# Tables for register loads, each placed at a multiple of sixteen words

**Trace summary.** How to read it: one execution, slowest core, us unless ns; L and a number is a source line. 1 busy time by engine, 2 the same in 40 slices (tenths; PEclk the granted TensorE clock), 3 DMA queues, 4 the chain that set the end, 5 groups by cost and what they waited for, 6 DMA issues and landing times.

```text
span 4916.9 us, 72958 instructions
## 1 busy us (share of the span) xinstructions
PE 3727.3 (76%) x19701; PEld 2951.3 (60%) x19715; DVE 1444.1 (29%) x4770; ACT 1109.5 (23%) x2169; POOL 2402.4 (49%) x2482
## 2 busy tenths in 40 slices
PE   5500077689999989877777656879997999889996
PEld 4500066569477689655554445655555888778885
DVE  8500087560000000254442433431233222122222
ACT  3200026600000000013453564007441111111111
POOL 0777787774000000077772656750003777557774
PEclk8555589899999989755555555558895555555555
DMA  3300024629878888412334332135571222322222
GB/s 138 71 2 2 2 81 155 219 83 306 276 232 266 294 311 284 165 45 54 72 75 86 88 87 66 26 55 201 193 241 36 54 52 52 36 49 53 53 52 30
DMA packets 439576, 570.54 MB, mean 116 GB/s; under 512 B 262443, under 2 KB 286652, under 8 KB 433820
## 3 DMA queue, kind: packets, MB, share of 16 engines
q1 hardware_dynamic: 358588, 472.40, 30.4%
q0 software_dynamic: 79712, 82.19, 9.6%
q10 hardware_dynamic: 1152, 14.48, 0.7%
HBM read 440.99 MB, written 127.84 MB: 116 GB/s over the span
## 4 chain that ended last, share of the span: by engine, by line
PE 38%; POOL 33%; issue 14%; DVE 5%; ACT 5%; DMA 3%; DVEq 1%; ACTq 1%; POOLq 0%; SPq 0%
POOL arena L662 26%; PE ps L796 11%; POOL records_p L620 8%; PE ps L872 6%; PE ps L820 5%; PE ps L758 4%; PE ps L921 2%; PE ps L901 2%; PE ps L1012 2%; DMA arena<-adj 1%; DVE arena L1542 1%; ACT arena L1186 1%; PE ps L923 1%; ACT ps L1190 1%; PE ps L1066 1%
## 5 line engine op out<-in xcount | busy, mean ns | idle before, releaser
L662 POOL DMA_INDIRECT arena<-table,arena x1664 | 1581.3, 950 | 1092.4 <-DMA table<-arena 542.0
L901 PE MATMUL ps<-arena 128*128 128x64 f32 x3328 | 790.2, 426 | 239.4 <-ACT arena L1233 114.1
L901 PEld LDWEIGHTS ps<-arena 128*128 128x128 f32 x3328 | 733.1, 329 | 323.2 <-issue 311.5
L758 PE MATMUL ps<-arena 128*128 128x256 f32 x1456 | 358.4, 404 | 507.7 <-DVE arena L1542 434.4
L758 PEld LDWEIGHTS ps<-arena 128*128 128x128 f32 x1456 | 286.6, 201 | 580.5 <-issue 540.0
L796 PE MATMUL ps<-arena 128*128 x5000 | 571.2, 278 | 20.7 <-DMA arena<-adj 20.6
L796 PEld LDWEIGHTS ps<-arena 128*128 128x128 f32 x5000 | 568.7, 194 | 24.1 <-DMA arena<-adj 13.4
L651 POOL DMA_DIRECT2D table<-arena x10 | 5.5, 551 | 1008.7 <-DVE arena L1672 921.3
L620 POOL DMA_INDIRECT records_p<-arena,slot_p x391 | 379.5, 970 | 233.8 <-issue 123.1
L641 POOL DMA_INDIRECT records_d<-arena,slot_d x391 | 427.3, 1093 | 121.1 <-issue 118.0
L921 PE MATMUL ps<-arena 128*128 128x256 bf16 x728 | 285.2, 392 | 181.6 <-ACT ps L1190 106.7
(11 more groups left out here) (273 smaller groups left out, 3715.5 us busy)
## 6 DMA issues: line engine op xcount, KB each, us to landing
arena<-adj SPq DMA_DIRECT2D x750, 320.0 KB, 3.5
adj<-arena SPq DMA_DIRECT2D x25, 1600.0 KB
arena<-cnt_s SPq DMA_DIRECT2D x50, 800.0 KB, 4.5
arena<-cnt_d SPq DMA_DIRECT2D x50, 800.0 KB, 4.4
arena<-table,arena POOLq DMA_INDIRECT x1664
arena<-records_d SPq DMA_DIRECT2D x104, 256.0 KB, 3.2
records_d<-arena SPq DMA_DIRECT2D x16, 884.0 KB, 13.3
arena<-records_d ACTq DMA_DIRECT2D x8, 1768.0 KB, 9.8
```

Of the source, the lines that this page charges most:

```text
L662: nc.gpsimd.indirect_dma_start(out=msg_ring[:, s, j * F:(j + 1) * F], out_offset=None, in_=tables[n], in_offset=bass.IndirectOffsetOnAxis( ...
L758: last = nc.tensor.matmul(ps[:, bass.ds(cols[j], SB)], to_f[s][:, j, :], from_f[s][:, j, :], start=False, stop=False, skip_group_check=True)
L901: last = nc.tensor.matmul(ps[:, bass.ds(c, d)], sel_ring[:, s, j, :], rhs, start=False, stop=False, skip_group_check=True)
```

**Old kernel.**

| what | value |
|---|---|
| time, median of 3 runs | 4917.43 us (4916.14 to 4919.89) |
| the profiled execution's own time | 4918.77 us |
| its span | 4916.9 us |
| busy: PE, PEld | 3727.3 us, 2951.3 us |
| busy: POOL, DVE, ACT | 2402.4 us, 1444.1 us, 1109.5 us |
| share of the chain that ended last: POOL issuing gathers (line 662) | 25.7% |
| share of that chain: PE in the adjacency stage (line 758) | 3.9% |
| chain in 3750 to 4275 us (third gather pass): POOL line 662, issue | 74.8%, 24.1% |

**Reference program.**

```python
edge_index = stack([src, dst])
x = layernorm(x + tag(x, src, dst, edge_weight))            # 6 hops: segment_sum(x[cols] * vals)
x = layernorm(x + rgcn(edge_index, x, edge_type))           # 2 layers: segment_sum(h[type, src], dst)
x = layernorm(x + hypergraph(x, edge_index))                # 2 layers, sums both ways
x = layernorm(x + mpnn(x, edge_attr, src, dst))             # 2 layers: segment_sum(relu(W[h_src, e] + b), dst)
```

**Modification.** Each table begins at a multiple of sixteen words and takes a whole number of sixteens.

```diff
-        to = [wo[0]]
+        to = [-(-wo[0] // 16) * 16]
 
         def table(n):
+
             v = at(to[0], n, I32)[0:1]
-            to[0] += n
+            to[0] += -(-n // 16) * 16
             return v
 
         slot_a = table(TP)
         banks_of7 = table(NGC)
         free_a, free_c = table(NGA), table(2 * NGC)
         full_a, full_c = table(CHUNKS), table(PAIRS)
         blks_of4 = table(TILES // 4)
         no = [to[0]]
```

**Predicted.** The prediction let the change act only through register loads and accesses to moved buffers, bounded by PE's 22.5 us of idle time in the adjacency stage. Its terms summed to 0 us on 4917; it predicted 4916 us, 4903 to 4926.

**Outcome.** New time over old: 0.9881, so faster.

The changed kernel takes 4857.06 us (median of 4 runs, 4853.9 to 4861.37) where the kernel before takes 4916.78 us: a ratio of 0.9881, 95% interval 0.9863 to 0.9898, or about 60 us less. The profiled execution of after took 4854.06 us, its span 4852.2 us.

A forecast was written before the change was run, and what follows sets the result against it.

The forecast's parts named there:

- A load costs by its words, near 240 ns each, wherever it begins, so there is nothing to win: Register loads on PE and ACT: near 240 ns per further word at odd or even starts, crossing sixteens free; no gain.
- The 22.5 us that PE waited with no releaser named are the only idle time there that shorter loads could take away: Adjacency stage: only PE's 22.5 us of waits with nothing shown as releaser could shrink with shorter loads.
- my strongest case for faster: Adjacency stage: aligned eight-word loads come as one read, 22.5 us idle and little more show, about 4892 us.
- Up to 1669 ns in each of 91 groups, 152 us of the queue, of which most is hidden: Faster case, PE's eight-word loads: 1978 - 309 = 1669 ns saved per group, 152 us of queue, little beyond 22.5 us showing.
- The moved zero_f and xT: take zero: Moved buffers read by ACT and PE: no row prices their alignment, so their effect was taken as zero.

**Why the prediction was wrong.**

The forecast was no change, 4916 us; the kernel took 4857.06 us where it had taken 4916.78, 60 us (1.2%) less. The main cause: PE's sequencer loads eight table words into registers for each of 91 groups of the adjacency stage, and that load took 595 ns (median) at its new address and 1978 ns at the old one. The idle time of PE that ended within 0.4 us of the end of such a load was 63.7 us before the change and 0.9 us after it. The stage fell from 448.0 to 391.3 us. With this one table moved alone the kernel took 4857.91 us; with all the others moved and this one left, 4914.53 us against 4914.59 us of the kernel before.

- **"A load costs by its words, near 240 ns each, wherever it begins, so there is nothing to win": this step failed.** I read it from loads of eight words that all began at 2 or 10 modulo 16 and from pairs at odd words. They vary where a load crosses a multiple of sixteen, and there I was right that crossing costs nothing: with the table at 4 modulo 16, where every second load crosses, the median was 593 ns. But among the loads of several words none began at a multiple of four, so the rows could not say what such a start does. The Trainium skill, "Runtime: NRT & Kernel Launch", section "Instruction fetch mechanics", puts a register load at about 200 ns per register "even for bulk"; it speaks of the register loads that the runtime injects, and these are the kernel's own, from SBUF. Before the change the trace is near that (1978 / 8 = 247 ns); at a multiple of four words it is not (595 / 8 = 74 ns), and the measurement decides.
- **"The 22.5 us that PE waited with no releaser named are the only idle time there that shorter loads could take away": this step failed too.** It bounded my strongest case for faster, one read for all eight words, at about 4892 us. The load also stood behind waits that the view puts down to DVE (16.3 us) and ACT (24.9 of its 50.8 us): in these groups too the first matmul started within 0.4 us of the end of its load, 63.7 us of idle time in all. Taking that away let 20.8 us of waits for ACT's copies appear elsewhere, so 41.8 us of idle time came out. The rest of the gain, 14.9 us, is PE's own busy time. The granted clock averaged 0.94 of full in the stage and 0.96 after, between the two levels of 1.2 and 2.4 GHz: behind some idle gaps a group ran 5.2 us or more instead of 3.72, 12 groups before and 6 after. 41.8 us of idle time and 14.9 us of busy time make the 56.7 us.
- **"Up to 1669 ns in each of 91 groups, 152 us of the queue, of which most is hidden": right that most is hidden.** Summed over the traces the loads of eight words took 224.5 us before and 71.3 us after, 153.2 us less, and 57 us came out. That the sum is so near 152 us is luck: the estimate took one read in every group, about 309 ns, where the median was 595 ns, and left out that the loads of before ran long. A sequencer that is quicker than the 3.72 us that PE and DVE need for a group gained nothing further (31 groups of the changed kernel run in one piece at 3.72 us each), and in the middle of the stage ACT's copies end PE's waits in both kernels.
- **What I did not weigh: the maximum in the same row.** The median load was 1978 ns, the longest 6057, and the long ones cost most: 24 loads took over 15% more than the median, and of the 63.7 us 45.8 stood behind 19 of these and 17.9 behind 46 loads of ordinary length. The one that began at 681.0 us took 3969 ns, and the matmuls that needed it started at 685.20 us after 2.82 us of idle time. At the new place the longest took 1852 ns. The long loads fall where finished rows of the matrix are stored from SBUF: 22 of the 24 before, and all 17 that were over 15% longer after, ran while packets of that store kept the 16 DMA engines busy for over a fifth of the load's time; of the 67 others before only 3 ran beside any such packet. That the store is what lengthens them was not tested by a run.
- **"The moved zero_f and xT: take zero": right**, as the two halves of the change show.
- That the time of the load counts, and not the address in some other way, was tested by doses. With the new addresses kept and the eight words loaded as one four and four ones (2.2 us a group) the kernel took 4921.47 us; as four pairs (2.7 us a group) 4961.53 us, above the kernel before.

What stays open: in what pieces the sequencer reads. A load of four words at a multiple of four took 340 ns, one of eight 595 ns, one word 305 ns, a pair at an even word 545 ns. That fits one read for each aligned four and one for each word otherwise, but only these sizes and starts were measured. Loads of three, of sixteen, or of eight at an odd word were not tried, and no run moved the start of `arena`, from which the places are counted. Open too is whether the stores from SBUF are what lengthens some of the loads.

**What to carry to other kernels.**

A sequencer's register loads are not in the busy time of any engine, yet they can pace a loop: add up what the sequencer does for a group and set it beside the engine's own time for that group (here a group came every 3.97 us where 3.72 was to be had), and look at the longest loads as well as at the median. Where eight words are loaded at once, let each load begin at a multiple of four words (595 ns instead of 1978); for single words and for pairs alignment brought nothing. And before a rule is read from rows, ask which cases the rows do not contain.

**What the runs showed of the hardware.**

- A register load of eight words from SBUF took 593 to 595 ns at the median when it began at 0, 4, 8 or 12 modulo 16 words, and 1978 to 1987 ns when it began at 2 or 10. Pairs at even words took 545 ns, no less than the 538 ns of pairs at odd words.
- Loads ran longer at times, beside DMA stores from SBUF for the most part: the slow kind up to 6.06 us instead of 1.98, the fast kind up to 1.85 us instead of 0.6.
- The view of waits can name an engine that had nothing to do with a wait: the gap ahead of the matmul at 1008.61 us is put down to DVE, whose tiles for that group had been ready since 1004.04 us, and the matmul came 0.3 us after its register load ended. In 65 of 91 groups it came within 0.4 us.
